# The order of one attention block: where the scores and the products with V stand between the projections

## Chip, cores and metric

One core of one Trainium2 chip runs the whole program. The metric is device time in microseconds (us): the median of several runs of one launch. One further run was taken under the hardware profiler; its rows are what the text reads.

## What is computed

A tower over 1024 rows `x` of 2048 features: two encoders (real and imaginary), attention over 4 tokens with 8 heads of 64, a mixing stage and a top network. The change lies in the attention, of which the reference says:

```python
sr = enc(er_W1, ...); si = enc(ei_W1, ...)          # (B, 4, 512) each
qr, kr, vr = (heads(sr @ W.T + b) for W, b in ...)  # likewise qi, ki, vi from si
ar = einsum('bhnd,bhmd->bhnm', qr, kr) + einsum('bhnd,bhmd->bhnm', qi, ki)
ai = einsum('bhnd,bhmd->bhnm', qi, kr) - einsum('bhnd,bhmd->bhnm', qr, ki)
w = softmax(sqrt(ar**2 + ai**2 + 1e-8) * HD**-0.5)
out_r = einsum('bhnm,bhmd->bhnd', w, vr)            # likewise out_i
```

## The kernel before

Everything is float32, split into a high and a low part; `mm3` (lines 35 to 40) makes each product of three matmuls (high by high, high by low, low by high), so lines 38 to 40 in a row of the profile are matmuls of any stage. `low_part` (line 43) is one subtraction, so line 45 is a low part of any stage. Four stages run one after the other: encoder, attention (`attention_stage`, line 351), mixing, top.

The attention stage runs 16 blocks: two passes over the heads (four heads each, as two pairs j = 0 and 1), each pass over eight blocks of 128 batch rows. One block is one call of `body` on each engine, with counters in semaphores between them. The order on each engine is written out by hand; an engine runs its own list in order, and a step that waits holds up all that stand behind it. The first block is called with `begins=True`; there is no earlier block whose weights it could apply.

On TensorE a block consists of:

- `project(k, 0)` to `project(k, 7)` (line 826), twelve matmuls of 512 columns each, into three PSUM banks in turn. i = 0 to 3 are the real parts, 4 to 7 the imaginary ones; within each: keys and queries of pair 0, then keys and queries of pair 1. `free_bank` (line 814) makes projection i wait until the low part of projection i - 3 has been taken out of the bank.
- `turned(k - 1, i)` (line 869), four transposes of the previous block's softmax weights, between the projections 2 to 5.
- `attend(k - 1, h)` (line 881), the products of those weights with V, one for each head, twelve matmuls of 128 columns.
- `scores(k, j)` (line 855), the products of queries and keys of pair j in four groups of six matmuls (256 columns). It waits for the low part of projection 2j + 5 (`lo_made`), and for the two turned halves of the keys (`kr_turned`, `ki_turned`). There are two banks (`s_ps`), so groups 2 and 3 wait until VectorE has masked groups 0 and 1 (`s_masked`); the next pair's groups 0 and 1 wait for groups 2 and 3 in the same way.
- `values(k, 8)` to `values(k, 11)` (line 841), the projections to V, 24 matmuls of 256 columns each.

The other engines follow. ScalarE (`body`, line 583) takes the high part of each projection (`high_of_qk`, line 527, two instructions), copies the turned real keys (`turn_kr`), the high part of the transposed weights, and the four results of `attend` (`attended_out`, line 566), which SyncE then stores (`store`, line 464). VectorE (`body`, line 769) takes the low parts (`low_of_qk`, line 690, two instructions; the high part must be there), negates and moves the imaginary keys (`turn_ki`, line 704, after the low part of projection 4 or 6), multiplies the scores by a mask (`masked`, line 723, one instruction a group, into `prod`) and sums them (`reduce`, line 735, for all four groups of a pair). `prod` has one buffer, so `masked(k, 1, ...)` waits for `reduce(k, 0)`. After `reduce(k, 1)` the softmax is done in small steps between the low parts of V. GpSimd takes low parts of the next block's input (after ScalarE's high parts, which wait for V products of this block) and spreads the weights for the next block's transposes.

Before the change TensorE's order from projection 5 on, in short:

```python
project(k, 5); attend(k - 1, 0); attend(k - 1, 1)
project(k, 6); scores(k, 0); project(k, 7)
attend(k - 1, 2); attend(k - 1, 3); scores(k, 1)
for i in range(8, 12): values(k, i)
```

Of the kernel before, what the change touches and what calls it, by code (L numbers as in the profile page):

```python
# [350 lines left out]
def attention_stage(nc, s_dram, w_qkv, b_qk, b_v, mask_dram, ident_dram, o_dram):  # L351
# [16 lines left out]
    with ExitStack() as ctx:  # L368
# [65 lines left out]
        def piece_of(i):  # L434

            return i // 2

        def projection(i):

            return (i % 4) // 2, i // 4, i % 2  # L440
# [73 lines left out]
        def _(act):  # L514
            def high_of_w(i):
                act.wait_ge(w_in[i % 2], 16 * (i // 2 + 1))
                nc.scalar.copy(w_hi[:, i], w_stage[:, i % 2]).then_inc(w_hi_made, 1)
# [9 lines left out]
            def high_of_qk(k, i):  # L527

                j, ri, is_q = projection(i)
                nth = k * PROJ + i  # L530
                act.wait_ge(proj_done, nth + 1)
                if i in (0, 2) and follows(k):
                    act.wait_ge(s_done, (2 * k + j - 1) * G)
                to = slice(ri * HD, (ri + 1) * HD)
                for h in range(2):
                    head = (head_base + 2 * j + h)
                    out = qs[to, j, 0, h] if is_q else kk[to, j, 0, h, 0]
                    ins = nc.scalar.activation(out.rearrange("p g x -> p (g x)"),
                                               proj_ps[h * HD:(h + 1) * HD, i % NPROJ], ACT.Identity,
                                               bias=bqk[to, 1 - is_q, head:head + 1])  # L540
                ins.then_inc(hi_made, 1)

            def turn_kr(k, j):

                act.wait_ge(lo_made, k * PROJ + 2 * j + 1)
                nc.scalar.copy(kk[HD:P, j, :, :, 1].rearrange("p l h g x -> p (l h) (g x)"),
                               kk[0:HD, j, :, :, 0].rearrange("p l h g x -> p (l h) (g x)").bitcast(F32)
                               ).then_inc(kr_turned, 1)
# [9 lines left out]
            def high_of_wt(k, grp):  # L558
                nth = k * 4 + grp
                act.wait_ge(tr_done, nth + 1)  # L560
                if grp == 0 and follows(k):
                    act.wait_ge(av_done, k * HPP)
                nc.scalar.copy(wt_hi[:, 4 * grp:4 * grp + 4].rearrange("p q c -> p (q c)"), x_ps[:, TURN_BANK[grp]]
                               ).then_inc(wt_hi_made, 1)
# [10 lines left out]
            def root(k):  # L575
                act.wait_ge(sq_ready, k + 1)
                nc.scalar.activation(mag[:], mag[:], ACT.Sqrt, bias=eps[:], scale=1.0 / HD).then_inc(mag_made, 1)
# [5 lines left out]
            def body(k, p_before, begins=False, ends=False):  # L583

                for i in range(QKB):
                    high_of_qk(k, i)
                    if not begins and i in (1, 2, 3, 4):
                        high_of_wt(k - 1, i - 1)
                    if i in (1, 3):
                        turn_kr(k, i // 2)  # L590
                    if not begins and i in (5, 7):
                        for h in range(i - 5, i - 3):
                            attended_out(k - 1, p_before * HPP, h)
                    if begins and i < 4:
                        high_of_w(2 + i)
                high_of_v(k, QKB)
                root(k)
                high_of_v(k, QKB + 1)
                if not ends:
                    for slot in range(DT):  # L600
                        high_of_s(k + 1, slot)
                exponential(k)
                high_of_v(k, QKB + 2)
                high_of_v(k, QKB + 3)
                if not ends:
                    for slot in range(DT, SLOTS):
                        high_of_s(k + 1, slot)
# [77 lines left out]
        def _(dve):  # L685
# [4 lines left out]
            def low_of_qk(k, i):  # L690

                j, ri, is_q = projection(i)
                dve.wait_ge(hi_made, k * PROJ + i + 1)
                to = slice(ri * HD, (ri + 1) * HD)
                for h in range(2):
                    head = head_base + 2 * j + h
                    hi, lo = (qs[to, j, part, h] if is_q else kk[to, j, part, h, 0] for part in range(2))
                    ins = nc.vector.scalar_tensor_tensor(
                        lo.rearrange("p g x -> p (g x)"), proj_ps[h * HD:(h + 1) * HD, i % NPROJ],
                        bqk[to, 1 - is_q, head:head + 1], hi.rearrange("p g x -> p (g x)").bitcast(F32),  # L700
                        ALU.add, ALU.subtract)
                ins.then_inc(lo_made, 1)

            def turn_ki(k, j):

                dve.wait_ge(lo_made, k * PROJ + 2 * j + 5)
                nc.vector.tensor_scalar(kk[0:HD, j, :, :, 1].rearrange("p l h g x -> p (l h) (g x)"),
                                        kk[HD:P, j, :, :, 0].rearrange("p l h g x -> p (l h) (g x)").bitcast(F32),
                                        -1.0, None, ALU.mult).then_inc(ki_turned, 1)
# [13 lines left out]
            def masked(k, j, gs):  # L723

                if j == 1:
                    dve.wait_ge(reduced, 2 * k + 1)
                for g in gs:
                    nth = (2 * k + j) * G + g
                    dve.wait_ge(s_done, nth + 1)
                    nc.vector.tensor_tensor(prod[:, g].rearrange("p (x b) -> p x b", b=GB),  # L730
                                            s_ps[:, g % NS].rearrange("p (x b) -> p x b", b=GB),
                                            mask[:].unsqueeze(1).broadcast_to([P, 4 * N, GB]),
                                            ALU.mult).then_inc(s_masked, 1)
# [35 lines left out]
            def body(k, begins=False):  # L769
                for i in range(4):  # L770
                    low_of_qk(k, i)
                    if begins:
                        low_of_w(2 + i)
                    elif i:
                        low_of_wt(k - 1, i - 1)
                low_of_qk(k, 4)
                turn_ki(k, 0)
                if not begins:
                    low_of_wt(k - 1, 3)
                low_of_qk(k, 5)  # L780
                masked(k, 0, (0, 1))
                low_of_qk(k, 6)
                masked(k, 0, (2, 3))
                turn_ki(k, 1)
                low_of_qk(k, 7)
                reduce(k, 0)
                masked(k, 1, range(G))
                reduce(k, 1)
                magnitude2(k)
                low_of_v(k, QKB)  # L790
                less_top(k)
                low_of_v(k, QKB + 1)
                weights(k)
                low_of_v(k, QKB + 2)
                low_of_v(k, QKB + 3)
# [15 lines left out]
        def _(pe):  # L811
# [14 lines left out]
            def project(k, i):  # L826

                j, ri, is_q = projection(i)
                free_bank(k, i)
                w_ready(k, i)  # L830
                piece = piece_of(i)
                for dt in range(DT):
                    slot = ri * DT + dt
                    if i in (0, 4):
                        pe.wait_ge(si_lo_made if ri else sr_lo_made, k * DT + dt + 1)
                    cols = slice((2 * dt + 1 - is_q) * P, (2 * dt + 2 - is_q) * P)
                    mm = mm3(nc, proj_ps[:, i % NPROJ], (w_hi[:, piece, cols], w_lo[:, piece, cols]),
                             (s_hi[:, slot], s_lo[:, slot]), dt == 0, dt == DT - 1)
                mm.then_inc(proj_done, 1)
# [55 lines left out]
            def body(k, begins=False):  # L895
                project(k, 0)
                project(k, 1)
                for i in range(4):
                    if not begins:
                        turned(k - 1, i)  # L900
                    project(k, 2 + i)
                if not begins:
                    attend(k - 1, 0)
                    attend(k - 1, 1)
                project(k, 6)
                scores(k, 0)
                project(k, 7)
                if not begins:
                    attend(k - 1, 2)
                    attend(k - 1, 3)  # L910
                scores(k, 1)
                for i in range(QKB, PROJ):
                    values(k, i)
# [951 lines left out]
```

## Time and profile before

| | us |
|---|---|
| median of 3 runs (3407.06 to 3408.08) | 3407.15 |
| the profiled execution's own time | 3404.11 |
| its span, first to last instruction | 3402.3 |
| TensorE busy in the span | 3109.2 (91%) |
| VectorE, ScalarE, GpSimd busy | 1363.4, 1440.3, 1324.3 |

Times inside the trace count from the start of the span. A row of a timeline gives the start, the duration, the engine, the line, the operation, what is written from what is read, how many instructions were merged, and in brackets the idle time before it with what ended it. PE is TensorE, PEld its weight load, DVE VectorE, ACT ScalarE, POOL GpSimd, SP SyncE. Durations of matmuls overlap their neighbours', since they are pipelined; the distance between two starts is what a step takes.

### The profile page before, as it was taken

How to read it: one execution, taken by the hardware profiler on the slowest of the kernel's cores; microseconds unless marked ns; L12 is line 12 of the kernel's file. 1: busy time of each engine (PE TensorE's matmuls, PEld its weight loads, DVE VectorE, ACT ScalarE, POOL GpSimd, SP SyncE). 2: the span in 40 equal slices, each digit the busy share in tenths (PEclk: the TensorE clock that was granted, in tenths of full speed). 3: DMA queues.
4: the chain of work that ended last, by engine and by line, in shares of the span. 5: the costliest groups of instructions: out<-in, count | busy, mean ns of one | idle time of the engine just before them, and what ended most of it. 6: DMA issues, size and time to landing. Idle time of an engine off the chain costs nothing. (4 is left out here: it accounts for less than half of the span.)

```text
span 3402.3 us, 46190 instructions
## 1 busy us (share of the span) xinstructions
PE 3109.2 (91%) x14800; PEld 2563.8 (75%) x14800; DVE 1363.4 (40%) x1582; ACT 1440.3 (42%) x2247; POOL 1324.3 (39%) x978
## 2 busy tenths in 40 slices
PE   8999999999999999988999999997999999347776
PEld 6888888877888888867888888885777777235555
DVE  1014433001014332006666666664211221599994
ACT  3224646223234545225655655664212321345443
POOL 4444445444444444442322532234300200366671
PEclk9999999999999999998999999998999999668889
DMA  4332333432333333333222322214221310320100
GB/s 149 96 109 93 96 120 130 161 123 85 96 109 96 98 115 127 121 124 103 69 57 66 93 66 52 71 40 136 71 92 49 99 49 37 109 75 31 53 31 7
DMA packets 225831, 297.77 MB, mean 88 GB/s; under 512 B 20176, under 2 KB 122960, under 8 KB 223568
## 3 DMA queue, kind: packets, MB, share of 16 engines
q1 hardware_dynamic: 209744, 260.89, 25.5%
q10 hardware_dynamic: 14976, 35.66, 2.8%
q8 instruction: 54, 0.88, 0.1%
q0 software_dynamic: 1024, 0.07, 0.1%
q14 instruction: 33, 0.27, 0.0%
HBM read 244.11 MB, written 52.43 MB: 87 GB/s over the span
## 5 line engine op out<-in xcount | busy, mean ns | idle before, releaser
L45 POOL TENSOR_TENSOR w_lo<-w_raw,w_hi 128x512 fp32r<-128x512 f32 x548 | 715.1, 1308 | 803.1 <-ACT w_hi L181 802.9
L181 ACT CAST w_hi<-w_raw 128x512 fp32r<-128x512 f32 x548 | 339.5, 623 | 852.8 <-PE enc_mm L40 834.3
L38 PE MATMUL enc_mm<-x_hi,w_hi 128*128 128x512 f32 x1664 | 651.5, 392 | 22.2 <-DVE x_lo L45 21.8
L40 PE MATMUL enc_mm<-x_hi,w_lo 128*128 128x512 f32 x1664 | 649.2, 390 | 0.0
L39 PE MATMUL enc_mm<-x_lo,w_hi 128*128 128x512 f32 x1664 | 649.2, 390 | 0.0
L38 PEld LDWEIGHTS enc_mm<-x_hi,w_hi 128*128 128x128 f32 x1664 | 313.5, 188 | 89.0 <-DVE x_lo L45 22.2
L39 PEld LDWEIGHTS enc_mm<-x_lo,w_hi 128*128 128x128 f32 x1664 | 313.5, 188 | 65.8 <-issue 1.0
L40 PEld LDWEIGHTS enc_mm<-x_hi,w_lo 128*128 128x128 f32 x1664 | 313.3, 188 | 65.2
L45 POOL TENSOR_TENSOR s_lo<-s_raw,s_hi 128x512 fp32r<-128x512 f32 x128 | 161.5, 1293 | 511.2 <-ACT s_hi L525 511.2
L38 PE MATMUL proj_ps<-s_hi,wq_hi 128*128 128x512 f32 x512 | 207.8, 406 | 18.6 <-DMA att_ident<-ident 18.6
L38 PE MATMUL ri_ps<-wi_hi,at_hi 128*128 128x512 f32 x512 | 203.3, 397 | 13.7 <-DVE at_lo L1117 13.7
L40 PE MATMUL ri_ps<-wi_hi,at_lo 128*128 128x512 f32 x512 | 202.7, 396 | 0.0
L39 PE MATMUL ri_ps<-wi_lo,at_hi 128*128 128x512 f32 x512 | 202.6, 396 | 0.0
L40 PE MATMUL proj_ps<-s_hi,wq_lo 128*128 128x512 f32 x512 | 201.2, 393 | 0.0
L38 PE MATMUL enc_mm<-h_hi,w_hi 128*128 128x512 f32 x512 | 201.0, 393 | 0.0
L39 PE MATMUL proj_ps<-s_lo,wq_hi 128*128 128x512 f32 x512 | 200.7, 392 | 0.0
L40 PE MATMUL enc_mm<-h_hi,w_lo 128*128 128x512 f32 x512 | 199.4, 389 | 0.0
L39 PE MATMUL enc_mm<-h_lo,w_hi 128*128 128x512 f32 x512 | 199.3, 389 | 0.0
L287 DVE TENSOR_TENSOR acc<-acc,norm 128x512 f32<-128x512 f32 x64 | 86.7, 1354 | 209.8 <-ACT norm L187 209.8
L303 DVE TENSOR_TENSOR acc<-acc,pre_r 128x512 f32<-128x512 f32 x32 | 31.8, 994 | 307.0 <-ACT pre_r L203 307.0
L38 PE MATMUL proj_ps<-wq_hi,s_hi 128*128 128x256 f32 x512 | 145.2, 284 | 0.0
L39 PE MATMUL proj_ps<-wq_lo,s_hi 128*128 128x256 f32 x512 | 145.1, 283 | 0.0
(205 smaller groups left out, 6124.7 us busy)
## 6 DMA issues: line engine op xcount, KB each, us to landing
w_raw<-w_enc SPq DMA_DIRECT2D x548, 256.0 KB, 2.7
s_raw<-s_both SPq DMA_DIRECT2D x128, 256.0 KB, 3.7
s_both<-s_out ACTq DMA_DIRECT2D x64, 256.0 KB, 2.2
attended<-o_sb SPq DMA_DIRECT2D x128, 128.0 KB, 2.3
o_raw<-attended SPq DMA_DIRECT2D x128, 128.0 KB, 2.5
mixed<-ri_out ACTq DMA_DIRECT2D x32, 512.0 KB, 2.6
states<-mixed SPq DMA_DIRECT2D x8, 2048.0 KB, 7.9
pre_i<-xT SPq DMA_DIRECT2D x8, 1024.0 KB, 10.5
```

The source lines that it names most:

```text
L38: nc.tensor.matmul(out, w_hi, x_hi, start=start, stop=False, **more)
L39: nc.tensor.matmul(out, w_hi, x_lo, start=False, stop=False, **more)
L40: return nc.tensor.matmul(out, w_lo, x_hi, start=False, stop=stop, **more)
L45: return engine.tensor_tensor(lo, full, hi.bitcast(F32), ALU.subtract)
L181: nc.scalar.copy(w_hi[:, ch], w_raw[:, ch]).then_inc(w_hi_made, 1)
L287: nc.vector.tensor_tensor(acc2[:], acc2[:], norm[:, 0], ALU.add).then_inc(sq_summed, 1)
L303: nc.vector.tensor_tensor(acc[:], acc[:], pre[ENC[g]][:, f, :], ALU.add).then_inc(summed, 1)
```

## The change

Three orders change; no instruction is added or taken away.

- TensorE: `project(k, 6)` stands directly behind `project(k, 5)`. `attend(k - 1, 0)` and `attend(k - 1, 1)` stand between `project(k, 6)` and `project(k, 7)`. `scores(k, 0)` stands behind `project(k, 7)`, ahead of `attend(k - 1, 2)`.
- ScalarE: the copies of the first two results of `attend` stand behind the high part of projection 6 instead of 5; those of the last two stay behind that of projection 7.
- VectorE: the low part of projection 6 and `turn_ki(k, 1)` stand ahead of the first masks, the low part of projection 7 between the masks of groups 0, 1 and of groups 2, 3.

```diff
--- before.py
+++ after.py
@@ -588,8 +588,8 @@
                         high_of_wt(k - 1, i - 1)
                     if i in (1, 3):
                         turn_kr(k, i // 2)
-                    if not begins and i in (5, 7):
-                        for h in range(i - 5, i - 3):
+                    if not begins and i in (6, 7):
+                        for h in range(2 * i - 12, 2 * i - 10):
                             attended_out(k - 1, p_before * HPP, h)
                     if begins and i < 4:
                         high_of_w(2 + i)
@@ -778,11 +778,11 @@
                 if not begins:
                     low_of_wt(k - 1, 3)
                 low_of_qk(k, 5)
+                low_of_qk(k, 6)
+                turn_ki(k, 1)
                 masked(k, 0, (0, 1))
-                low_of_qk(k, 6)
+                low_of_qk(k, 7)
                 masked(k, 0, (2, 3))
-                turn_ki(k, 1)
-                low_of_qk(k, 7)
                 reduce(k, 0)
                 masked(k, 1, range(G))
                 reduce(k, 1)
@@ -899,12 +899,12 @@
                     if not begins:
                         turned(k - 1, i)
                     project(k, 2 + i)
+                project(k, 6)
                 if not begins:
                     attend(k - 1, 0)
                     attend(k - 1, 1)
-                project(k, 6)
+                project(k, 7)
                 scores(k, 0)
-                project(k, 7)
                 if not begins:
                     attend(k - 1, 2)
                     attend(k - 1, 3)
```

## Rows read from the trace of the kernel before

**Rows 1.** Stretches: us, busy us of each engine, PEclk, DMA share, GB/s:

```profile
1517.00:2335.00 818.00, 762.01 (x4865) 684.81 (x4864) 510.84 (x694) 478.11 (x680) 248.20 (x206) 0.98 0.28 70
...
1560.00:1562.00 2.00, 1.84 (x8) 1.84 (x9) 0.26 (x2) 0.00 (x0) 0.00 (x0) 0.50 0.96 358
2013.00:2016.00 3.00, 2.45 (x12) 2.46 (x12) 2.85 (x3) 0.61 (x1) 0.00 (x0) 0.62 0.64 151
```

**Rows 2.** TensorE's waits, third to last block: us in total, times, longest:

```profile
PEld s_ps L38 <- DVE prod L730: 22.2, 28, 1.6
...
PE s_ps L38 <- DVE prod L730: 15.4, 13, 1.4
...
PEld s_ps L38 <- issue: 10.4, 13, 0.8
```

**Rows 3.** First V product of the first and last block: start, us, instruction:

```profile
1576.39 0.41 PE L38 MATMUL proj_ps<-wq_hi,s_hi 128*128 128x256 f32 x1
...
2312.50 0.28 PE L38 MATMUL proj_ps<-wq_hi,s_hi 128*128 128x256 f32 x1
```

**Rows 4.** TensorE's timeline in the seventh block, the first product of each step:

```profile
1848.76 0.48 PE L38 MATMUL proj_ps<-s_hi,wq_hi 128*128 128x512 f32 x1
...
1851.61 0.22 PE L38 MATMUL turn_av_ps<-wt_hi,v_hi 128*128 128x128 f32 x1
...
1854.24 0.45 PE L38 MATMUL proj_ps<-s_hi,wq_hi 128*128 128x512 f32 x1
...
1857.03 0.28 PE L38 MATMUL s_ps<-kk,qs 128*128 128x256 f32 x1
...
1860.22 0.40 PE L38 MATMUL proj_ps<-s_hi,wq_hi 128*128 128x512 f32 x1
...
1862.97 0.22 PE L38 MATMUL turn_av_ps<-wt_hi,v_hi 128*128 128x128 f32 x1
...
1866.42 0.38 PE L38 MATMUL s_ps<-kk,qs 128*128 128x256 f32 x1 [0.67 <-DVE qs L698]
...
1869.28 0.39 PE L38 MATMUL s_ps<-kk,qs 128*128 128x256 f32 x1 [1.16 <-DVE prod L730]
...
1870.82 0.28 PE L38 MATMUL proj_ps<-wq_hi,s_hi 128*128 128x256 f32 x1
```

**Rows 5.** VectorE's timeline in the seventh block, from lo5 to the last masks:

```profile
1854.28 1.52 DVE L698 SCALAR_TENSOR_TENSOR qs<-proj_ps,bqk,qs 64x512 fp32r<-64x512 f32 x2
1857.94 1.41 DVE L730 TENSOR_TENSOR prod<-s_ps,att_mask 128x512 f32<-128x512 f32 x2 [2.14 <-PE s_ps L40]
1859.38 1.52 DVE L698 SCALAR_TENSOR_TENSOR kk<-proj_ps,bqk,kk 64x512 fp32r<-64x512 f32 x2
1860.93 1.29 DVE L730 TENSOR_TENSOR prod<-s_ps,att_mask 128x512 f32<-128x512 f32 x2
1862.25 1.22 DVE L707 TENSOR_SCALAR kk<-kk 64x2048 fp32r<-64x2048 f32 x1
1864.57 1.52 DVE L698 SCALAR_TENSOR_TENSOR qs<-proj_ps,bqk,qs 64x512 fp32r<-64x512 f32 x2 [1.10 <-ACT qs L538]
1866.12 2.29 DVE L737 TENSOR_REDUCE arai<-prod 128x64 f32<-128x2048 f32 x1
1868.53 1.29 DVE L730 TENSOR_TENSOR prod<-s_ps,att_mask 128x512 f32<-128x512 f32 x2
```

**Rows 6.** ScalarE's timeline in the seventh block, high half of P7:

```profile
1863.17 1.37 ACT L538 ACTIVATE qs<-proj_ps,bqk 64x512 fp32r<-64x512 f32 x2 [4.57 <-PE proj_ps L40]
```

**Rows 7.** TensorE's timeline in the first block: S0, and the third group of S1:

```profile
1560.16 0.58 PE L38 MATMUL s_ps<-kk,qs 128*128 128x256 f32 x1 [3.41 <-DVE qs L698]
...
1573.66 0.58 PE L38 MATMUL s_ps<-kk,qs 128*128 128x256 f32 x1
```

**Rows 8.** VectorE's timeline in the first block: lo4 and lo5:

```profile
1555.78 1.52 DVE L698 SCALAR_TENSOR_TENSOR kk<-proj_ps,bqk,kk 64x512 fp32r<-64x512 f32 x2 [0.18 <-ACT kk L538]
...
1558.59 1.52 DVE L698 SCALAR_TENSOR_TENSOR qs<-proj_ps,bqk,qs 64x512 fp32r<-64x512 f32 x2
```

## Prediction

> **What bounds the kernel now.** I read the views in this order: stretches by stage, the waits of TensorE, the starts of its products in one block, and VectorE and ScalarE in the same block. The change touches only the attention stage, 818 us of the span, in which TensorE computes for 762 us at a mean granted clock of 0.98 [rows 1]; what can be won there is the rest. The waits say where it lies: score products (s_ps) and their weight loads wait for the masked product `prod`, 22.2 + 15.4 us in 41 waits [rows 2]. These waits overlap in part, so I take prices from starts instead. The V products begin at 1576.39 in the first block and 2312.50 in the sixteenth [rows 3]: 736.1 / 15 = 49.07 us a block, and the starts between are as even. Any block will do; I use the seventh.
>
> Short names: P4 to P7 projections, A01 and A23 the two pairs of products with the previous block's weights, S0 and S1 the scores of the head pairs, V the value projections; lo4 to lo7, ki1, masks and reduce are VectorE's steps.
>
> Read rows 4 as start to start: P5 1848.76, A01 1851.61 (2.85 later), P6 1854.24 (2.63), S0 1857.03 (2.79), P7 1860.22 (3.19), A23 1862.97 (2.75), S1 1866.42 (3.45), its third group 1869.28 (2.86), V 1870.82 (1.54). Undisturbed, A takes 2.63 and half a score step 1.43 (twelve products 0.119 us apart, from starts). So idle time is 0.82 ahead of S1, 1.43 in it, 0.33 in S0: 2.58 us of 22.06.
>
> Rows 5 show its cause. S1 needs lo7; lo7 starts at 1864.57 because its high half starts only at 1863.17, when P7 has ended [rows 6]. VectorE stands still 1.10 us ahead of it. Then reduce (1866.12) and the masks of S1 (1868.53) follow back to back, and the third group of S1 starts 0.75 after the first of those masks. So **the end of each block is set by P7, lo7, reduce, mask**; S0 sits ahead of P7 and delays it.
>
> **The change, step by step.** No product, element or DMA is added or removed. In a normal block, with the durations of rows 4 and 5 on the new order:
> - P5 keeps its start, 1848.76. P6 starts at 1851.61. A projection followed by A takes 2.75 (P7 to A23), so A01 starts at 1854.36, P7 at 1856.99, S0 at 1859.78: **2.75 later than before**.
> - P6's bank needs lo3 and P7's needs lo4; both stand ahead of lo5 in VectorE's order, and lo5 starts at 1854.28, before P7 does. A01 reads weights split before P5 ended.
> - lo6 needs the high half of P6; like that of P7 it starts 0.20 after the projection and takes 1.37 [rows 4, 6]: 1854.56 to 1855.93. VectorE, done with lo5 at 1855.80, runs lo6 to 1857.5 and ki1 (1.22) to 1858.7. Behind them wait the masks of S0. Those cannot start before S0 + 0.91 = 1860.69 [rows 4, 5], so the two moved steps cost nothing; without that 2.0 us of cover they would cost up to 2.8 us (1.52 + 1.22).
> - From S0 the chain is VectorE's. Two masks from 1860.69; lo7 1.44 after their start (as 1857.94 to 1859.38), 1862.13; masks 3 and 4 at +1.55, 1863.68; reduce at +1.32, 1865.00; masks of S1 at +2.41, 1867.41; third group of S1 at +0.75, 1868.16; V at +1.54, **1869.70**. Before: 1870.82. Gain **1.12 us a block**.
> - lo7's high half is ready: P7 ends at 1859.78, plus 0.20 and 1.37 is 1861.35, 0.8 us before VectorE asks.
> - A23 follows S0 at 1862.97 as before, S1 at 1865.60, with lo7 done at 1863.65. So the idle 0.82 ahead of S1 vanishes, while its third group waits until 1868.16 instead of 1867.03. **The next late thing is the mask behind reduce.**
> - ScalarE's two copies of A01 move behind P6's high half, with their product: 2.75 later. They lie between that cast and P7's, where ScalarE has some 4 us for two short steps. SyncE's stores queue behind them, issue as much later, and nobody needs them before the same buffer is rewritten for A23, which stands where it did. GpSimd's queue is not touched; its work, like the exponential and the next block's operands, hangs on V and moves with it.
>
> Fifteen blocks: 15 x 1.12 = **16.8 us**.
>
> The first block has no A, and its price isn't seen before. S0 stood idle 3.41 us for lo5 [rows 7], which ended at 1558.59 + 1.52 = 1560.11; lo4 ended at 1557.30 [rows 8]. P7, which needs lo4's bank, can now run from 1557.35 to 1560.14, inside that idle time, and S0 starts at 1560.16 as before. VectorE: lo6 to 1561.66, ki1 to 1562.91, masks at 1562.94, then as above lo7 1564.38, masks 1565.93, reduce 1567.25, masks 1569.66, third group 1570.41, V 1571.95, against 1576.39: 4.4 us at full clock. But the granted clock was 0.50 after that idle time [rows 1], the lower level of 1.2 GHz, and the last half of S1 took 1576.39 - 1573.66 = 2.73 us [rows 3, 7] where block seven's took 1.54. Idle stretches of 1 to 2.3 us remain in the new first block. If they bring that level back, the half costs 1.2 more and S0's late groups some 0.6: 2.6 us. I take **3.8**, nearer the upper end, since the long idle time is filled; bounds 2.5 and 4.5.
>
> Sum: 16.8 + 3.8 = 20.6 us. The profiled execution took 3404.11 us (span 3402.3) and would take 3383.5; the median of the runs shown is 3407.15, 3.0 above it. Taking the difference off the median: **3386.5 us**. The later stages start earlier by the same amount and are otherwise left alone. About 0.2% (6.8 us) is what a measurement tells from no change.
>
> **A rule beside it.** In the first block a 3.41 us idle stretch is followed by the 1.2 GHz level; in the tenth block the granted clock fell to 0.62 [rows 1], with the two short idle times ahead of and in S1 that every block has. The Trainium skill (TensorE: Matmul & The Clock Gate, section on HAM oscillation) warns of long idle gaps between products, each of which makes the next ones start cold. By it alone the first block, its long gap gone, would stay warm: 4.4 instead of 3.8, 3385.9 us. The first block agrees with the page, the tenth shows that shorter gaps can do it too.
>
> **The rivals.**
> 1. *The chain is longer than its rows.* Thirteen S1 starts show 10.4 us for which the profile names no releaser [rows 2], 0.8 each, and S1 in the seventh block starts 0.33 after lo7's end (1864.57 + 1.52). If such a delay turns up at a wait that ends last now, 0.3 to 0.8 us a block go: 4.5 to 12 us less, so 3391 to 3398.5. For it: the row. Against: the third group of S1, which ends last, already carries its delay in the 0.75.
> 2. *All idle time goes.* If the mask behind reduce weren't on the path, V would follow at 1867.03 + 1.43, 2.36 us a block, or 35 + 4.4: 3368. Against: reduce alone is 2.29 and needs all four masks.
> 3. *Given back at the next block's head.* V comes 1.12 earlier, but if the next projections waited for operands tied to something else, V to P5 would stretch by 1.1: 3403, within 0.2%. Against: ScalarE's casts and GpSimd's splits hang on V; the loads of s are issued a block ahead.
> 4. *Slower, by the clock.* The new order puts S0 and S1 closer, with their two gaps some 6 us apart. If TensorE fell to 1.2 GHz from S0 on in every block, S0's second group would come 12 x 0.094 = 1.1 us later, which delays the mask chain as much, and S1's last half costs 1.2 more: 2.3 lost against 1.12 won, 15 x 1.2 = 18 us slower less 2.5 in the first block: 3423. It decides from 1.12 us lost a block. For it: the tenth block. Against: blocks 2 to 9 and 11 to 16 have 2.25 us of gaps in S1's neighbourhood and don't fall; the new ones have 1.13, and TensorE is busy for 11 us ahead of S0.
>
> **How the numbers follow.** Forecast 0.80; rival 1 0.10; rival 2 0.03; rival 3 0.04; rival 4 0.03. In the forecast case a block gives 0.9 to 1.4 us (0.2 for each of the steps costed from another place), so 16 to 25.5 us with the first block: 3381.5 to 3391. Reaching into rival 1 and for 1 us of spread on the fast side, the range is 3380 to 3395. Faster by over 0.2%: forecast, rivals 1 and 2, 0.93; within: rival 3, 0.04; slower: 0.03.
>
> **What would show it.** V to V near 47.9 us instead of 49.07. S0 behind P7, lo7 starting straight behind the second mask with no wait for ScalarE. S1 directly behind A23, one gap of about 1.1 us ahead of its third group, released by `prod`. No 3.4 us gap ahead of the first S0. It is wrong if S1's first group waits for `qs`, if the masks of S0 start over 1 us behind S0, if the granted clock in these stretches falls in many blocks, or if V to P5 grows.

## Result and profile after

The changed kernel takes **3386.3 us** (median of 6 runs, 3378.88 to 3389.6), the kernel before 3406.32 us beside it (6 runs): a ratio of 0.9942, with a 95% interval of 0.9929 to 0.9954, so 16 to 24 us faster. The forecast was 3386.5 us and 20.6 us.

The profiled execution took 3378.88 us with a span of 3377.1, which is 25.2 below the span shown of before. The trace splits this: 17.75 us from the first block's V to the last block's, 4.77 from the first projection to the first V, and 2.7 that lie outside the blocks (1.05 ahead of the first projection, 1.66 behind the last V), in stages that the change doesn't touch.

The first V product of the first and of the last block (start, us, instruction), which answers to [rows 3]:

```profile
1570.57 0.28 PE L38 MATMUL proj_ps<-wq_hi,s_hi 128*128 128x256 f32 x1
...
2288.93 0.28 PE L38 MATMUL proj_ps<-wq_hi,s_hi 128*128 128x256 f32 x1
```

718.36 / 15 = 47.89 us a block, against 49.07: 1.18 less. The starts between are even to 0.01 us; the tenth block, which had lost 0.3 us to a fallen clock before, keeps its clock here.

TensorE in the seventh block, the first product of P5, A01, P7, S0, A23, S1, its third group and V. It answers to [rows 4]:

```profile
1837.01 0.48 PE L38 MATMUL proj_ps<-s_hi,wq_hi 128*128 128x512 f32 x1
...
1842.58 0.22 PE L38 MATMUL turn_av_ps<-wt_hi,v_hi 128*128 128x128 f32 x1
...
1845.21 0.45 PE L38 MATMUL proj_ps<-s_hi,wq_hi 128*128 128x512 f32 x1
...
1847.99 0.28 PE L38 MATMUL s_ps<-kk,qs 128*128 128x256 f32 x1
...
1851.19 0.23 PE L38 MATMUL turn_av_ps<-wt_hi,v_hi 128*128 128x128 f32 x1
...
1853.82 0.33 PE L38 MATMUL s_ps<-kk,qs 128*128 128x256 f32 x1
...
1856.38 0.39 PE L38 MATMUL s_ps<-kk,qs 128*128 128x256 f32 x1 [0.91 <-DVE prod L730]
...
1857.91 0.28 PE L38 MATMUL proj_ps<-wq_hi,s_hi 128*128 128x256 f32 x1
```

Read it as start to start. P5 and P6 take 5.57, A01 2.63, P7 2.78; S0 begins 10.98 us behind P5 where it began 8.27 behind it before. S1 follows A23 after 2.63, so nothing waits for lo7 any more. Of the three idle times of before one is gone (ahead of S1), one has shrunk (2.56 instead of 2.86 from S1 to its third group, 1.43 being undisturbed), and the 0.33 in S0 is as it was. From P5 to V it is 20.90 us, against 22.06.

VectorE in the same block, from lo6 on: lo6, ki1, two masks, lo7, two masks, reduce, the first masks of S1. It answers to [rows 5]:

```profile
1844.19 1.52 DVE L698 SCALAR_TENSOR_TENSOR kk<-proj_ps,bqk,kk 64x512 fp32r<-64x512 f32 x2
1845.74 1.22 DVE L707 TENSOR_SCALAR kk<-kk 64x2048 fp32r<-64x2048 f32 x1
1848.91 1.41 DVE L730 TENSOR_TENSOR prod<-s_ps,att_mask 128x512 f32<-128x512 f32 x2 [1.95 <-PE s_ps L40]
1850.35 1.52 DVE L698 SCALAR_TENSOR_TENSOR qs<-proj_ps,bqk,qs 64x512 fp32r<-64x512 f32 x2
1851.90 1.29 DVE L730 TENSOR_TENSOR prod<-s_ps,att_mask 128x512 f32<-128x512 f32 x2
1853.22 2.29 DVE L737 TENSOR_REDUCE arai<-prod 128x64 f32<-128x2048 f32 x1
1855.63 1.29 DVE L730 TENSOR_TENSOR prod<-s_ps,att_mask 128x512 f32<-128x512 f32 x2
```

The only wait in this chain stands ahead of S0's first mask, 1.95 us, and it ends with a product of TensorE. From there on the starts are 1.44, 1.55, 1.32 and 2.41 apart: VectorE never stands still until S1's masks. lo7 follows the masks with no wait for ScalarE (before: 1.10 us). ScalarE shows why:

```profile
1842.78 1.38 ACT L538 ACTIVATE kk<-proj_ps,bqk 64x512 fp32r<-64x512 f32 x2 [1.34 <-PE proj_ps L40]
...
1845.41 0.69 ACT L571 ACTIVATE o_sb<-turn_av_ps,bv 128x512 f32<-128x512 f32 x1 [0.54 <-PE turn_av_ps L40]
1848.19 1.38 ACT L538 ACTIVATE qs<-proj_ps,bqk 64x512 fp32r<-64x512 f32 x2 [2.10 <-PE proj_ps L40]
```

P6's high half, the second copy of A01, P7's high half: the last one begins 0.20 after P7 and is done at 1849.57, while VectorE asks at 1850.35. What remains of TensorE's waits on scores, third block to last (us in total, times, longest; see [rows 2]):

```profile
PEld s_ps L38 <- DVE prod L730: 19.4, 28, 1.1
...
PE s_ps L38 <- DVE prod L730: 12.8, 14, 0.9
```

The line with no named releaser (10.4 us) has gone, with the waits for lo7.

Next, the first block and the clock: the first products of S0 and of S1's third group in that block, then two stretches (us, busy us of PE, PEld, DVE, ACT, POOL with counts, PEclk, DMA share, GB/s):

```profile
1559.05 0.33 PE L38 MATMUL s_ps<-kk,qs 128*128 128x256 f32 x1
...
1569.04 0.39 PE L38 MATMUL s_ps<-kk,qs 128*128 128x256 f32 x1 [1.89 <-DVE prod L730]
```

```profile
1559.00:1571.00 12.00, 7.01 (x53) 6.43 (x53) 11.27 (x14) 1.36 (x2) 0.00 (x0) 1.00 0.23 85
1618.00:2289.00 671.00, 657.27 (x4263) 593.04 (x4262) 441.26 (x603) 411.90 (x588) 218.19 (x180) 1.00 0.27 66
```

S0 started 24.34 us behind the first projection, as before (24.40), but P7 is now ahead of it; TensorE's granted clock is 1.00 in both stretches, where it fell to 0.50 in [rows 1].

### The profile page after: what moved, and what is told of

Its sections match the earlier page's. It is cut to its first block and busy times, and to the rows that moved or that the text cites. A ratio compares the mean times of both kernels' runs of the same rounds, so it can differ in the third digit from the quotient of the medians.

```text
span 3377.1 us, 46190 instructions
## 1 busy us (share of the span) xinstructions
PE 3099.9 (92%) x14800; PEld 2556.7 (76%) x14800; DVE 1363.1 (40%) x1582; ACT 1441.2 (43%) x2247; POOL 1324.5 (39%) x978
```

## The experiments

Each experiment changes the changed kernel, but for two that put a part of the change into the kernel before: the new orders in the first block alone, and VectorE's new order alone. V to V is the distance from the first V product of one block to that of the next, in the seventh block or where most blocks agree; "first" runs from the first projection to the first V. Ratios are against the kernel before, run beside it.

| kernel | V to V, us | first, us | median, us | ratio [95%] |
|---|---|---|---|---|
| before | 49.04 | 40.63 | 3406.3 | |
| the change | 47.89 | 35.86 | 3386.3 | 0.9942 [0.9929, 0.9954] |
| VectorE's order of before | 50.75 to 52.64 | 38.98 | 3438.8 | 1.0095 [1.0078, 1.0112] |
| ScalarE's order of before | 49.20 | 37.30 | 3406.4 | 0.9997 [0.9988, 1.0007] |
| ki1 behind the masks | 49.15 | 36.42 | 3403.2 | 0.9991 [0.9981, 1.0001] |
| A01 behind P5 | 48.56 | 35.71 | 3394.9 | 0.9967 [0.9954, 0.9979] |
| new orders in the first block alone | 49.04 | 35.95 | 3403.4 | 0.9990 [0.9981, 1.0000] |
| one more VectorE step ahead of the masks | 47.93 | 38.22 | 3387.4 | 0.9948 [0.9931, 0.9964] |
| three more | 49.35, one 53.4 | 41.40 | 3413.0 | 1.0019 [1.0009, 1.0028] |
| VectorE's new order alone | 58.0 | 44.84 | 3542.4 | 1.0402 [1.0381, 1.0422] |
| sums in halves | 47.04 | 35.26 | 3370.0 | 0.9889 [0.9873, 0.9906] |

**VectorE's order undone.**

```diff
-                low_of_qk(k, 6)
-                turn_ki(k, 1)
                 masked(k, 0, (0, 1))
-                low_of_qk(k, 7)
+                low_of_qk(k, 6)
                 masked(k, 0, (2, 3))
+                turn_ki(k, 1)
+                low_of_qk(k, 7)
```

> TensorE's and ScalarE's new orders, VectorE's order of before. Theory (from S0 on the block is set by VectorE's chain, and the steps between two masks lie on it at their full length): lo6 and ki1 come back into the chain, so from S0's masks to the first mask of S1 stand lo6 1.55, two masks, ki1 1.25, lo7 1.55, reduce, which is 2.8 us more than with the change: V to V 50.7 us instead of 47.89, the whole 15 x 2.8 + 1 = 43 us above the changed kernel, about 3429 us, slower than before by some 23 us. Rival (TensorE's order alone brings the gain, since it keeps TensorE fed while lo7 is made): 47.9 us a block, 3386 us.

Measured: 3438.8 us. The rival is out: without VectorE's order, TensorE's and ScalarE's lose 32 us. The blocks range from 50.75, the 2.8 us more that were expected, to 52.64, and the excess is clock. TensorE in the fourth block (S1, its third group, V), and two stretches in it:

```profile
1723.02 0.38 PE L38 MATMUL s_ps<-kk,qs 128*128 128x256 f32 x1 [2.34 <-DVE qs L698]
...
1725.87 0.58 PE L38 MATMUL s_ps<-kk,qs 128*128 128x256 f32 x1 [1.06 <-DVE prod L730]
...
1728.60 0.41 PE L38 MATMUL proj_ps<-wq_hi,s_hi 128*128 128x256 f32 x1
```

```profile
1723.00:1724.40 1.40, 1.39 (x11) 1.39 (x12) 1.40 (x1) 0.00 (x0) 0.00 (x0) 1.00 0.68 158
1726.00:1729.00 3.00, 3.00 (x14) 3.00 (x15) 1.26 (x3) 0.00 (x0) 0.00 (x0) 0.50 0.00 0
```

S1's third group takes 2.73 us up to V instead of 1.53; that stretch is granted 0.50, which is 1.2 GHz. TensorE had stood still for 2.34 us ahead of S1 and for 1.06 us ahead of the third group. The clock was still at 1.00 for the first 1.4 us of S1 and is 0.54 in the next 0.5 us, most of them products ahead of the second pause. So it fell behind one pause of 2.34 us, and the second came too late to matter. It fell around S1's start in 13 of the 15 later blocks, and in two it didn't.

**ScalarE's order undone.**

```diff
-                    if not begins and i in (6, 7):
-                        for h in range(2 * i - 12, 2 * i - 10):
+                    if not begins and i in (5, 7):
+                        for h in range(i - 5, i - 3):
```

> The change without ScalarE's part: the two copies of A01 stand behind P5's high part again, ahead of P6's. Theory: the second copy can't start before A01 is done, 1845.41 in the seventh block of the changed kernel's trace, so P6's high part starts at 1846.1 instead of 1842.8, lo6 and ki1 end at 1850.3, and the masks of S0 start 1.4 us later than the 1848.91 they have: 49.3 us a block, 15 x 1.4 = 21 us above the changed kernel, 3407 us, the gain of all later blocks gone. Rival (ScalarE has room, its order is free as the copies are short): 3386 us.

Measured: 49.20 us a block, 3406.4 us. ScalarE's rows (the second copy, then P6's high half), then VectorE's (lo6, ki1, S0's masks):

```profile
1854.80 0.69 ACT L571 ACTIVATE o_sb<-turn_av_ps,bv 128x512 f32<-128x512 f32 x1 [0.57 <-PE turn_av_ps L40]
1855.51 1.38 ACT L538 ACTIVATE kk<-proj_ps,bqk 64x512 fp32r<-64x512 f32 x2
```

```profile
1856.92 1.52 DVE L698 SCALAR_TENSOR_TENSOR kk<-proj_ps,bqk,kk 64x512 fp32r<-64x512 f32 x2 [3.48 <-ACT kk L538]
1858.48 1.22 DVE L707 TENSOR_SCALAR kk<-kk 64x2048 fp32r<-64x2048 f32 x1
1859.73 1.29 DVE L730 TENSOR_TENSOR prod<-s_ps,att_mask 128x512 f32<-128x512 f32 x2
```

The second copy waits for its product at the head of ScalarE's queue, P6's high half behind it starts at 1855.51, and lo6 after that; in the changed kernel that high half starts 0.20 us after the end of P6. S0's masks start straight behind ki1, with no wait left. One step made late on an engine that is busy 42% of the time in the kernel before costs all that the loop had won.

**The second turn put back.**

```diff
                 low_of_qk(k, 6)
-                turn_ki(k, 1)
                 masked(k, 0, (0, 1))
                 low_of_qk(k, 7)
                 masked(k, 0, (2, 3))
+                turn_ki(k, 1)
                 reduce(k, 0)
```

> The change with the second turn (ki1) behind the masks again, as before, lo6 left ahead of them. Theory: ki1 leaves the 1.95 us in which VectorE waits for S0 and stands in the chain with its 1.25 us: 49.1 us a block, 15 x 1.25 = 19 us above the changed kernel, 3405 us; the first block unchanged, since VectorE never waits there. Rival (the turn is hidden anywhere, S1 being late for other reasons): 3386 us.

Measured: 49.15 us a block and 3403.2 us. The step costs its length and the pause behind it, 1.25, once it stands between the masks and the sum. The first block was to stay unchanged and took 0.6 us more, 0.4 of them ahead of S0, where nothing differs.

**A01 put back behind P5,** with ScalarE's copies behind P5's high half.

```diff
-                project(k, 6)
                 if not begins:
                     attend(k - 1, 0)
                     attend(k - 1, 1)
+                project(k, 6)
                 project(k, 7)
                 scores(k, 0)
```

> The change with A01 (the first two products with V) and their copies left behind P5, as before; P6, P7 and S0 follow in the new order. Theory: S0 stands where the change puts it, but P6 ends 2.7 us later, so its high part is ready at 1846.8 instead of 1844.2 in the seventh block, lo6 and ki1 end at 1849.6, and the masks of S0 start 0.75 us later than 1848.91: 48.6 us a block, 15 x 0.75 = 11 us above the changed kernel, about 3397 us; so A01's place is worth what keeps lo6 and ki1 inside VectorE's free time. Rival (only S0's place behind P7 matters, A01's does not): 47.9 us a block, 3386 us.

Measured: 48.56 us a block, 3394.9 us. VectorE's lo6, ki1 and S0's masks:

```profile
1850.27 1.52 DVE L698 SCALAR_TENSOR_TENSOR kk<-proj_ps,bqk,kk 64x512 fp32r<-64x512 f32 x2 [2.83 <-ACT kk L538]
1851.82 1.22 DVE L707 TENSOR_SCALAR kk<-kk 64x2048 fp32r<-64x2048 f32 x1
1853.08 1.29 DVE L730 TENSOR_TENSOR prod<-s_ps,att_mask 128x512 f32<-128x512 f32 x2
```

VectorE waits 2.83 us for P6's high half, and the masks follow ki1 without a pause: the free time has moved to where nothing can use it. So the place of A01 is worth 0.67 us of the 1.15, because it makes P6 end early.

**The first block alone.** The new orders of TensorE and VectorE stand in an `if begins:`, the old ones in its `else`.

> The new orders in the first block alone, where no previous weights are applied; every later block in the order of before. Theory (the first block's gain is its own, P7 filling the time in which TensorE waited for lo5 and so keeping it at the 2.4 GHz level): from the first projection to the first V 35.9 us as with the whole change instead of 40.6, then 49.05 us a block as before: 4.8 us below the kernel before, about 3402 us by the runs of before in this study, too little to tell from no change by the times, so the trace decides. Rival (the first block's gain depends on the others, or its idle time moves to the second block): the second block takes 50 us or more.

Measured: the first block takes 35.95 us, all later ones 49.04 (two of them 49.3 and 49.4). 4.7 us are the first block's own.

**More work in VectorE's free time.** One step, then three, of

```diff
                 turn_ki(k, 1)
+                nc.vector.tensor_reduce(spare[...], kk[HD:P, 1, 0, :, 0]..., AX_X, ALU.add)
                 masked(k, 0, (0, 1))
```

> The change with one more VectorE step between ki1 and the masks of S0: a sum over 1024 elements a partition, which nothing reads, estimated at 1.2 us from the 2.29 us of the sum over 2048. Theory (VectorE has 1.95 us there in which it waits for S0): V to V stays 47.89; only the first block, where it never waits, takes 1.2 us more: 3387 us. Rival (every step on VectorE counts, as TensorE's waits are for VectorE): 49.1 us a block, 3405 us.

> The change with three such steps there, 3.5 us together. Theory: 1.95 us of them are hidden, the other 1.6 us delay S0's masks and all behind them: 49.5 us a block, 15 x 1.6 + 3.5 = 27 us above the changed kernel, 3413 us. Rival (hidden altogether, because S1's masks have their own slack): 47.89 us a block; rival (all counts): 51.4 us a block, 3440 us.

Measured: 47.93 and 49.35 us a block, 3387.4 and 3413.0 us. The extra steps and the masks behind them, with one and with three:

```profile
1850.73 1.22 DVE L713 TENSOR_REDUCE spare<-kk 64x2 f32<-64x1024 f32 x1
1852.68 1.41 DVE L736 TENSOR_TENSOR prod<-s_ps,att_mask 128x512 f32<-128x512 f32 x2 [0.73 <-PE s_ps L40]
```

```profile
1860.53 3.47 DVE L713 TENSOR_REDUCE spare<-kk 64x2 f32<-64x1024 f32 x3
1864.01 1.29 DVE L736 TENSOR_TENSOR prod<-s_ps,att_mask 128x512 f32<-128x512 f32 x2
```

With one step 0.73 us of waiting for S0 are left, and the block is as long as without it (47.93 against 47.89); with three no wait is left. 3 x 1.16 - 1.95 = 1.5 us were to be seen and 1.46 were (in one block 5.5, where the granted clock fell). The free time is some 2 us and no more. What was missed is the first block. With one step it took 2.4 us more instead of 1.2, and the second block 1.1 us more. With three it took 5.5 more instead of 3.5, so that the 3413 us came out in part by luck: this was made up for by 1.46 us a block where 1.6 were forecast. The first block with one step, S0's third group and two stretches:

```profile
1563.79 0.39 PE L38 MATMUL s_ps<-kk,qs 128*128 128x256 f32 x1 [3.06 <-DVE prod L736]
```

```profile
1564.00:1568.00 4.00, 2.82 (x18) 2.56 (x18) 3.89 (x6) 0.00 (x0) 0.00 (x0) 0.66 0.01 2
1568.00:1572.00 4.00, 3.35 (x16) 3.06 (x16) 2.82 (x4) 0.00 (x0) 0.00 (x0) 0.50 0.00 0
```

TensorE was held up for 3.06 us in S0, the clock fell, and S1 and the first part of V ran at 1.2 GHz. With three steps the pause in S0 was 5.33 us, and the clock fell there too.

**VectorE's order alone,** with TensorE's and ScalarE's of before.

> VectorE's new order alone, TensorE's and ScalarE's as before. Theory: the masks of S0 now wait for lo6 and ki1 while S0 stands ahead of P7, so S0's second half waits 3.5 us longer, P7 and lo7 start as much later, and masks and sum follow lo7: 4.8 us a block above the kernel before, 53.8 us a block, about 3479 us or more (more if TensorE's clock falls in the longer waits). Rival (VectorE's order is what brings the gain): 3386 us.

Measured: 58.0 us a block and 3542.4 us, 4 us a block more than the chain of waits gives. The rows of one block (S0's third group, P7, A23, V) and a stretch:

```profile
1796.13 0.58 PE L38 MATMUL s_ps<-kk,qs 128*128 128x256 f32 x1 [3.57 <-DVE prod L730]
...
1798.86 0.63 PE L38 MATMUL proj_ps<-s_hi,wq_hi 128*128 128x512 f32 x1
...
1803.04 0.22 PE L38 MATMUL turn_av_ps<-wt_hi,v_hi 128*128 128x128 f32 x1
...
1812.23 0.41 PE L38 MATMUL proj_ps<-wq_hi,s_hi 128*128 128x256 f32 x1
```

```profile
1796.00:1799.00 3.00, 2.87 (x13) 2.88 (x14) 0.67 (x2) 0.00 (x0) 0.00 (x0) 0.50 0.00 0
```

S0's second half takes 2.73 instead of 1.53, P7 4.18 instead of 2.75, V (to the next P0, at 1825.23) 13.00 instead of 11.52: together 4.1 us. The granted clock fell in each of the three: 0.50 in the stretch shown, 0.63 from 1799 to 1803 in P7, 0.50 from 1812.3 to 1815.5 in V.

**Sums in halves,** the experiment on what is left.

```diff
-                reduce(k, 0)
-                masked(k, 1, range(G))
-                reduce(k, 1)
+                reduce(k, 0, 0)
+                masked(k, 1, (0, 1))
+                reduce(k, 0, 1)
+                masked(k, 1, (2, 3))
+                reduce(k, 1, 0)
+                reduce(k, 1, 1)
```

`reduce(k, j, half)` sums groups 2 * half and 2 * half + 1; the counters are set to four sums a block.

> The change with each sum over masked scores in two halves (groups 0 and 1, then 2 and 3); the masks of S1's first two groups stand between the halves of the first sum. Theory (what is left of TensorE's wait, 1.1 us a block ahead of S1's third group, is the full sum of 2.29 us standing ahead of S1's first mask): the first mask of S1 starts when S1's first group is done, 0.9 us earlier: 47.0 us a block, 15 x 0.9 + 1 = 14.5 us below the changed kernel, 3372 us, faster than both. Rival (the softmax behind it, which now ends later against V, or the overhead of four small sums, takes it back at the next block's transposes): V to P0 or P0 to P2 grows by about a microsecond and the time stays at 3386 us.

Measured: 47.04 us a block, **3370.0 us**, faster than both kernels. VectorE: half a sum, S1's first two masks, the other half, S1's last two:

```profile
1848.43 1.21 DVE L738 TENSOR_REDUCE arai<-prod 128x32 f32<-128x1024 f32 x1
1850.11 1.41 DVE L730 TENSOR_TENSOR prod<-s_ps,att_mask 128x512 f32<-128x512 f32 x2 [0.47 <-PE s_ps L40]
1851.43 1.21 DVE L738 TENSOR_REDUCE arai<-prod 128x32 f32<-128x1024 f32 x1
1852.77 1.29 DVE L730 TENSOR_TENSOR prod<-s_ps,att_mask 128x512 f32<-128x512 f32 x2
```

The masks of S1 now wait for TensorE (0.47), not TensorE for them. Two halves cost 1.21 each against 2.29 whole. The softmax behind them moved no later than its users could bear: V to V fell by 0.85.

## Why the prediction was right

**What bounds the kernel.** "The end of each block is set by P7, lo7, reduce, mask" held, and so did the shift from there to VectorE's chain. In the seventh block the steps had been put at 11.02 for S0, 0.91 to the masks, then 1.44, 1.55, 1.32, 2.41, 0.75 and 1.54; measured are 10.98, 0.92, 1.44, 1.55, 1.32, 2.41, 0.75 and 1.53. P5 to V was 20.94 in the forecast and 20.90 in the trace. Here durations taken from one order of steps held to 0.04 us in another.

**The sum.** 15 x 1.12 = 16.8 was 17.75: 1.15 in a normal block, the 0.3 that the tenth block's clock had cost, and 0.2 at the start of the second block, where the first block's fallen clock had reached into V. The first block was put at 3.8 and brought 4.77, above the bound of 4.5. So this term was mis-sized by 1 us. Of that 0.6 is a discount for a clock that didn't fall here, and 0.3 is the chain, which was shorter than worked out: lo5 ended 0.12 earlier after the first projection, S0's first two masks found both groups ready and took 1.32 to the next step, not 1.44, and from the sum to S1's masks it was 2.32, not 2.41. The two terms brought 22.5 us in the traces, 1.9 more than the forecast; that the medians came within 0.2 us of 3386.5 is luck, as runs of the changed kernel alone lie up to 11 us apart.

The forecast laid the slow half of S1 in the old first block to the 3.41 us ahead of S0. The trace of before shows a second long pause behind that, ahead of S1, and the clock full before it and fallen after it:

```profile
1570.62 0.58 PE L38 MATMUL s_ps<-kk,qs 128*128 128x256 f32 x1 [3.02 <-DVE qs L698]
```

```profile
1564.00:1569.00 5.00, 3.60 (x18) 2.76 (x18) 3.87 (x5) 1.35 (x2) 0.00 (x0) 1.00 0.00 0
1570.00:1576.00 6.00, 5.27 (x23) 4.97 (x24) 4.86 (x5) 0.00 (x0) 0.00 (x0) 0.50 0.00 0
```

The change took both pauses away, the second being the wait for lo7; the longest that is left from S0 on is 1.89. The price of a fall is no fiction. The experiment with ScalarE's old order has the same steps in its first block, took 37.30 there, and in S1's last half TensorE was granted

```profile
1570.00:1574.00 4.00, 3.62 (x17) 3.62 (x18) 2.38 (x5) 0.00 (x0) 0.00 (x0) 0.57 0.00 0
```

of the full clock: the half took 2.58 instead of 1.53, and V behind it 0.46 more, so 1.5 us, where the forecast had up to 1.8; the other 0.4 of the 37.30 lie ahead of S0. In the other three profiles with these steps the first block took 35.7 to 36.0.

**The moved steps cost nothing** while 2.0 us covered them: shown by the extra steps (1.95). **The order of the copies was costed at nothing too,** with room for "two short steps"; that holds only for the place they were given, and the old place cost 1.3 us a block.

**The rivals.** 1, a longer chain: no; the wait without a releaser went away with the waits for lo7. 2, all idle time: no; 1.1 us remained, for the sum ahead of S1's masks, as the halved sums show, which took 0.85 of it away. 3, given back at the next head: no; V to the next P5 is 26.99 us in both traces (1821.77 to 1848.76 before, 1810.02 to 1837.01 after). 4, the clock: not here, but its mechanism is real. In two experiments which lengthen TensorE's waits it made blocks longer than the waits alone: by up to 1.9 us with VectorE's old order, by some 4 with VectorE's new order alone.

**The rule beside it.** "By it alone the first block, its long gap gone, would stay warm": it did, and the rule's 4.4 was nearer than 3.8. The Trainium skill (TensorE: Matmul & The Clock Gate, section on HAM oscillation) warns of a long gap. The experiments agree where one idle time in S0 exceeds 3 us (3.06 in the first block with one step more, 3.57 in each later block with VectorE's new order alone). With VectorE's old order a shorter one, 2.34 us, was enough in most blocks. The forecast laid the tenth block's fall to two short idle times; in the trace S1 begins at 2013.55 behind the first of them (0.67 by its row), and the granted clock is 0.50 from 2013.8 on, while the second isn't there, as the slow products fill it. So that block is a case of one short idle time at most. What brought the clock down there stays open.

## What to carry to other kernels

Find the engine whose steps follow each other without a pause between two waits of the bounding engine, and count which steps stand in that stretch: here a step there cost its full length, and the same step a place earlier, in the time in which that engine waited anyway, cost nothing. A new order of several queues is one change: each step put back alone took away 0.4 of the gain or more, and VectorE's order moved alone lost 136 us. S0's place behind P7 was not put back alone, so its own share isn't shown. Durations and pauses read from the old trace could be laid on the new order to a few hundredths of a microsecond a block; in the experiments this held as long as no wait got long enough to bring the clock down.

## What was not expected of the hardware

The clock's price is hidden or paid according to what bounds the stretch. In the tenth block of before, S1's first half ran at 1.2 GHz (0.62 is the mean of the stretch in [rows 1]), and the third group still started 2.85 us behind S1, as in the other blocks (2.86), because it waits for VectorE anyway; the 0.3 us were lost in the last half, 1.85 instead of 1.54. Where the fall reached the projections (VectorE's order alone), it cost 4.1 us a block. And the same steps fell in one execution and not in another: the first block's S1 ended at 1.2 GHz in one profile and at 2.4 GHz in three, with the same starts to 0.02 us from S0 to S1's third group.

The spread between executions, some 10 us, seems to lie behind this stage. From the last weight load into `wt_ps` in the last stage to the end it is 67.1 us in the profile of before, 67.2 in that of after and 73.3 in that with ScalarE's old order; some stretches in between show lower granted clocks there (0.66 where before had 1.00). With one profile of each kernel, the rest of the spread stays open.
